# Turning queries by row halves, 32x32 causal masks, a split last feed-forward group and a new order of calls in a two-layer attention kernel

### What does this kernel compute?

```python
x = x + layernorm(attn(layernorm(x)))        # stage a
x = x + layernorm(two_layers(layernorm(x)))  # stage b, f and last
```

### What does the change do?

- Queries are turned by `a_turn_q`: sixteen transposes of 64 rows, the two halves into the two halves of a pair. The keys keep two full transposes (`a_turn_k`). ACT copies 1024 columns of queries and 256 of keys in two calls. `a_turn_back` is cut in the same manner, and `a_o` on DVE has three instructions in place of two.
- `qT_a` has five places, `v_a` five; two places of `qT_a` are the tensors `p_b` and `pT_b` of stage b, whose first two units wait for stage a (`a_p2`).
- Masks are sixteen 32x32 products a call in place of eight of 64x64, each over 32 columns of `nh` heads: they cover the diagonal squares alone. What lies above them is masked by the score products themselves, through seven of the unused contraction rows that POOL sets at the start with 14 memsets.
- `b_scores` uses 64x64 tiles for both kinds of units.
- Nine feed-forward groups: the last two hold one batch (256 columns) each, and so do the last two outputs.
- SP issues the weights of the first layer ahead of all maxima, and the first two value shifts between the maxima.
- All four lists of calls are in another order with other banks.

```diff
-PAIRED = BATCHES // 2
+PAIRED = BATCHES // 2 + 1
+A_BUFS = 5
...
+ load_attention(0)
+ maxima(0)
...
+ maxima(4)
+ windows(0)
+ maxima(5)
+ maxima(6)
+ windows(1)
+ maxima(7)
...
+        def a_turn_q(b, pair, *free):
+            t.wait_ge(S("a_qk"), b + 1)
...
+            w = PARTS // 2
+            for x in range(A_GROUP * TILES):
+                j, n = x // TILES, x % TILES
+                for h in range(2):
+                    r = slice(h * w, (h + 1) * w)
+                    m = t.transpose(full(2 * pair + h)[:, x * w:(x + 1) * w],
+                                    qk_a[r, n, j * A_KV:(j + 1) * A_KV, :].rearrange("p g r -> p (g r)"), ident[r, r])
...
-            t.wait_ge(S("a_st_out"), 3 * k + (2 if u == 0 else 3))
-        if k > 0:
+        if k < BATCH and u == 0:
+            t.wait_ge(S("a_kT_out"), k + 1)
+            t.wait_ge(S("a_qT_out"), k + 1)
+        if k > 0 and u == 0:
             t.wait_ge(ld_m, k * M_LOADS)
...
+            first = w - PARTS if queries else 0
+            for j in range(PARTS // ROWS):
                 for c in range(2):
+                    x = (2 * n + c + j) % A_GROUP
+                    r, o = slice(x * ROWS, (x + 1) * ROWS), slice(j * ROWS, (j + 1) * ROWS)
                     dst = full(banks[2 * n + c]).rearrange("p (h x) -> p h x", h=nh)
+                    m = t.matmul(dst[o, :, first + j * ROWS:first + (j + 1) * ROWS], ident_h[r, r],
+                                 (mask_q if queries else mask_k)[r, :].unsqueeze(1).broadcast_to([ROWS, nh, ROWS]),
+                                 start=False, stop=True, tile_position=(x * ROWS, j * ROWS), skip_group_check=True)
...
+    for i in range(SEQ // ROWS):
+        n, p = i // (PARTS // ROWS), i % (PARTS // ROWS)
+        r = slice(p * ROWS, (p + 1) * ROWS)
+        if i < SEQ // ROWS - 1:
+            m = g.memset(qk_a[r, n, 0:A_HEADS, A_D + 1 + i:A_D + SEQ // ROWS], 1.0)
+        if i > 0:
+            m = g.memset(qk_a[r, n, A_HEADS:A_QK, A_D + i:A_D + i + 1], NEG)
```

The new list of PE begins and ends so:

```diff
+ a_norm_t(0, 3)
+ busy(7, 1, 256)
+ a_proj(0, 4)
+ a_norm_t(1, 6)
+ a_proj(1, 7)
+ busy(5, 3, 256)
+ a_turn_k(0, 4, of("a_rope", 0))
+ a_turn_q(0, 0, ("w_copied", 2, 2), ("w_ready", 2, 2))
+ busy(5, 2, 256)
+ a_quad(0, 0, (3, 5, 6, 0), of("a_xnT_out", 1), of("a_qT_out", 0))
+ busy(2, 2, 256)
+ a_quad(0, 1, (2, 4, 1, 7), of("a_kT_out", 0), of("a_rope", 1))
+ a_quad(0, 2, (6, 3, 0, 5), of("a_mx", 0, 3, 12))
+ a_norm_t(2, 1, of("a_mx", 0, 6, 12))
+ a_turn_k(1, 1, of("a_xnT_out", 2))
+ a_proj(2, 2)
+ a_turn_m(0, 4)
+ a_norm_t(3, 1, of("a_kT_out", 1))
+ a_turn_q(1, 1, of("a_rope", 2), of("a_mx", 0, 9, 12))
+ a_quad(1, 0, (2, 7, 1, 0), of("a_qT_out", 1), of("a_mx", 0, 10, 12), of("a_xnT_out", 3))
+ a_quad(1, 1, (6, 4, 5, 3), of("a_mx", 0, 11, 12), of("a_mT_out", 0))
...
+ f_plain(8, 2, 6)
+ f_down(8, 0, 5, chunk("f_gate", 8, 2))
+ f_down(8, 1, 5)
+ f_down(8, 2, 5)
+ last_t(7, 2, group("f_x", 7))
+ last_t(8, 5, group("f_x", 8))
```

More of the change, by code:

```diff
@@ new lines, in _ @@
+            a_values(1, 3, 2)
+            a_quad(3, 4, (0, 5, 7, 1), of("a_mx", 3, 5, 12), of("a_exp", 2, 6, 12))
+            a_turn_back(1, 1, of("a_ov", 1, 1, 2), of("a_exp", 2, 7, 12))
+            a_quad(3, 5, (0, 7, 4, 6), of("a_mx", 3, 8, 12), of("a_exp", 2, 8, 12))
+            a_turn_o(1, 1, of("a_exp", 2, 9, 12))
+            a_turn_q(5, 1, of("a_o", 1))
+            a_norm_t(6, 4, of("a_exp", 2, 10, 12))
+            a_turn_m(3, 5, of("a_mx", 3, 9, 12))
+            a_values(2, 0, 4, of("a_xnT_out", 6))
@@ new lines, in _ @@
+            a_turn_o(3, 2, of("a_o", 3))
+            a_proj(7, 4)
+            a_turn_k(6, 1, unit("b_v", 2))
+            a_turn_back(4, 1, of("a_oT_out", 3))
+            a_quad(6, 0, (7, 6, 5, 0), unit("b_rot", 2), of("a_ov", 4, 1, 2))
+            a_out(3, 1, of("a_kT_out", 6))
+            a_turn_o(4, 3, of("a_o", 4))
+            b_turn_qk(1, 2, of("a_rope", 7), of("a_exp", 5, 0, 12))
+            a_quad(6, 1, (6, 0, 2, 3), of("a_mx", 6, 1, 12), of("a_exp", 5, 1, 12), of("a_oT_out", 4))
@@ new lines, in _ @@
+            b_v(8, 0, unit("b_v", 7))
+            b_proj(10, 2, of("a_o", 7))
+            b_turn_qk(8, 0, unit("b_v", 8), group("f_y", 0))
+            b_out(2, 3, unit("b_p", 6))
+            b_turn_p(6, 0, unit("b_trT_out", 8))
+            f_back_t(0, 7, unit("b_p", 7))
+            a_turn_o(7, 3, batch("b_x", 2))
+            b_values(6, 1)
+            b_turn_p(7, 0, unit("b_pT_out", 6))
+            a_out(7, 5, unit("b_rot", 10))
+            b_scores(8, 1, unit("b_o", 6), of("a_oT_out", 7))
@@ new lines, in _ @@
+            b_turn_qk(17, 0, group("f_y", 2), batch("b_x", 6))
+            b_v(16, 3, chunk("f_act", 1, 2))
+            f_back_t(2, 5, unit("b_p", 14))
+            b_scores(15, 0, unit("b_trT_out", 17))
+            b_turn_p(14, 1, unit("b_v", 16))
+            f_down(1, 0, 6, unit("b_rot", 19))
+            f_down(1, 1, 6)
+            f_down(1, 2, 6)
+            b_v(17, 2, unit("b_pT_out", 14))
+            b_values(14, 2)
+            f_gated(2, 0, 3)
+            f_gated(2, 1, 1, unit("b_p", 15))
@@ new lines, in _ @@
+            b_v(23, 1, chunk("f_act", 3, 1))
+            b_scores(24, 3, unit("b_rot", 26))
+            b_turn_p(22, 0, chunk("f_act", 3, 2), unit("b_v", 23))
+            f_norm_t(4, 5, unit("b_p", 22))
+            b_values(22, 2)
+            b_out(10, 1, unit("b_pT_out", 22))
+            f_down(3, 0, 0)
+            f_down(3, 1, 0)
+            f_down(3, 2, 0)
+            b_turn_p(23, 2, unit("b_o", 22), group("f_y", 4))
+            f_back_t(4, 1, batch("b_x", 10))
+            b_v(24, 3, unit("b_p", 23))
@@ new lines, in _ @@
+            b_scores(29, 1, chunk("f_gate", 5, 2), group("f_x", 4))
+            b_turn_p(28, 0, unit("b_trT_out", 30))
+            f_plain(5, 0, 4, unit("b_rot", 31))
+            b_out(13, 5)
+            f_plain(5, 1, 4, chunk("f_act", 5, 0))
+            b_values(28, 3)
+            f_norm_t(6, 1, unit("b_pT_out", 28))
+            b_v(30, 5, batch("b_x", 13))
+            f_plain(5, 2, 0)
+            b_turn_p(29, 3, unit("b_o", 28), unit("b_v", 29))
+            last_t(4, 3, unit("b_p", 29))
@@ new lines, in _ @@
+            b_turn_qk(31, 2, chunk("f_act", 5, 1), unit("b_v", 30))
+            b_values(29, 1)
+            f_down(5, 0, 7, unit("b_pT_out", 29))
+            b_scores(30, 2, unit("b_trT_out", 31))
+            f_back_t(6, 6)
+            b_scores(31, 1, unit("b_o", 29), ("last_n", 1, PAIRED - GROUPS))
+            f_down(5, 1, 7)
+            f_down(5, 2, 7)
+            b_v(31, 1, group("f_y", 6))
+            b_out(14, 6, group("f_yT", 6))
+            last_t(5, 7, group("f_x", 5))
+            b_turn_p(30, 0, chunk("f_act", 5, 2), unit("b_v", 31))
```

2484 lines of the change are left out of this document (1212 added, 1272 removed).

### Where does the old version spend its time?

One profiled execution on the slowest core, in us unless ns is written; L12 is line 12 of the kernel. 1 busy time (PEld: TensorE's weight loads), 2 busy tenths in 40 slices (PEclk: granted clock), 3 DMA queues, 4 the chain that ended last, 5 costly groups with the idle time before them and its releaser, 6 DMA issues.

```text
span 503.0 us, 14088 instructions
## 1 busy us (share of the span) xinstructions
PE 467.1 (93%) x5472; PEld 292.8 (58%) x5472; DVE 376.5 (75%) x725; ACT 343.7 (68%) x906; POOL 317.0 (63%) x250
## 2 busy tenths in 40 slices
PE   8879999999999898999799989999999899999992
PEld 6555766675664566756545656655654466556641
DVE  3835684678775986899868796958888879868576
ACT  1135656565567788878886797788674888998632
POOL 2322251445979899779989865868669966564011
PEclk9979999999999989999999989999999999999996
DMA  5022022000001001010000010100010001011002
GB/s 149 2 91 89 7 45 46 4 3 3 4 2 44 3 1 22 3 43 3 1 22 2 22 23 1 24 1 22 3 22 21 20 5 23 2 23 22 2 8 76
DMA packets 13453, 11.43 MB, mean 23 GB/s; under 512 B 4194, under 2 KB 10700, under 8 KB 13388
## 3 DMA queue, kind: packets, MB, share of 16 engines
q1 hardware_dynamic: 13388, 10.54, 8.3%
HBM read 5.16 MB, written 1.05 MB: 12 GB/s over the span
## 4 chain that ended last, share of the span: by engine, by line
PE 71%; ACT 9%; DVE 8%; issue 6%; POOL 5%; DMA 1%; SPq 0%; ACTq 0%; DVEq 0%; POOLq 0%
PE bank L464 10%; PE bank L558 8%; PE bank L679 7%; PE bank L638 5%; ACT bank L1268 5%; PE bank L648 5%; PE bank L567 5%; PE bank L500 4%; PE bank L693 4%; PE bank L619 4%; PE bank L578 3%; PE bank L477 3%; PE bank L596 3%; PE bank L600 2%; POOL r_qk L2346 2%
## 5 line engine op out<-in xcount | busy, mean ns | idle before, releaser
L2346 POOL TENSOR_TENSOR r_qk<-ss,minus_half 128x16 f32<-128x16 f32 x32 | 93.7, 2929 | 2.7
L1268 ACT ACTIVATE bank<-bank,mn_b 128x128 f32<-128x128 f32 x256 | 88.8, 368 | 4.1 <-DVE mn_b L1818 4.0
L2339 POOL TENSOR_TENSOR rc<-rc,rs 128x1024 f32<-128x1024 f32 x32 | 75.5, 2360 | 21.3 <-DVE rs L1810 21.3
L1751 DVE TENSOR_REDUCE mx_a<-bank 128x2 f32<-128x512 f32 (+1 forms) x96 | 61.7, 685 | 32.2 <-PE bank L477 31.8
L1221 ACT ACTIVATE pT_k<-bank 128x512 f32<-128x512 f32 x96 | 52.9, 597 | 38.4 <-PE bank L477 38.4
L558 PE MATMUL bank<-wqkv,xS 128*128 128x512 f32 x128 | 62.6, 612 | 1.7 <-issue 1.1
L464 PE MATMUL bank<-qT_a 32*128 32x128 f32 (+1 forms) x1024 | 57.4, 351 | 6.6 <-DVE mx_a L1751 3.3
L2353 POOL TENSOR_TENSOR rc<-rc,r_qk 128x1024 f32<-128x1024 f32 x32 | 60.8, 1902 | 2.8
L1268 ACT ACTIVATION_READ_ACCUMULATOR bank<-bank,mn_b 128x1 f32 x256 | 60.2, 235 | 0.0
L464 PEld LDWEIGHTS bank<-qT_a 32*128 32x128 f32 x1024 | 41.0, 192 | 19.8 <-issue 9.5
L679 PE MATMUL bank<-yfT,w 128*128 128x512 f32 (+1 forms) x96 | 49.1, 612 | 0.3 <-ACT v_b L1251 0.3
(11 more groups left out here) (125 smaller groups left out, 849.7 us busy)
## 6 DMA issues: line engine op xcount, KB each, us to landing
v_b<-v_b SPq DMA_DIRECT2D x32, 128.0 KB, 2.3
wqkv<-in_L_ffn_wqkv_dram SPq DMA_DIRECT2D x2, 768.0 KB, 4.4
out_dram<-pT_k SPq DMA_DIRECT2D x4, 256.0 KB, 2.4
x_all<-in_L_attn_x_dram SPq DMA_DIRECT2D x1, 768.0 KB, 5.0
w<-in_L_ffn_w_dram SPq DMA_DIRECT2D x2, 341.0 KB
wo<-in_L_ffn_wo_dram SPq DMA_DIRECT2D x2, 256.0 KB, 4.6
const<-consts_dram SPq DMA_DIRECT2D x1, 352.0 KB, 4.5
x_all<-in_L_attn_x_dram SPq DMA_DIRECT2D x1, 256.0 KB, 2.8
```

Source lines behind the costliest of these rows:

```text
L1268: m = s.activation(x, x, ACT.Exp, bias=mn_b[:, qt, c, p:p + 1], scale=-1.0, accum_out=sum_b[:, qt, c, p:p + 1])
L1751: v.tensor_reduce(mx_a[:, qt, h0:h0 + nh], full(src).rearrange("p (h k) -> p h k", h=nh), AX.X, ALU.max).then_inc(S("a_mx"), 1)
L2339: g.tensor_tensor(rc[:, k % 2, :, :], rc[:, k % 2, :, :], rs[:, k % 2, :, :], ALU.add).then_inc(S("b_add"), 1)
L2346: g.tensor_tensor(r_qk[:, n, :], ss[:, n, :], minus_half[:, :], ALU.pow).then_inc(S("b_r"), 1)
```

### How long did it take before?

| | us |
|---|---|
| runs | 502.02, 503.59, 502.34 |
| median | 502.34 |
| profiled execution, its own time | 504.87 |
| its span, first to last instruction | 503.0 |
| PE busy in the span | 467.1 |
| DVE, ACT, POOL busy | 376.5, 343.7, 317.0 |

### Did it help?

New time over old: 0.9716, so faster.

| | before | after |
|---|---|---|
| median of the runs, us | 502.43 (4 runs) | 487.95 (485.40, 486.34, 489.56, 492.14) |
| profiled execution, its own time | 504.87 | 492.14 |
| span, mean granted clock | 503.0, 0.978 | 490.3, 0.979 |

The ratio is 0.9716, with a 95% interval of 0.9639 to 0.9793: faster by 14.5 us where 19.5 was forecast. So the direction was right, the time lies in the range that was given (472 to 497), and the size is 3 to 5 us short. The experiments show that the terms behind the size were wrong by more than that, in two directions. Runs that lie more than 1.5% above the fastest of their kernel, all at a granted clock of 0.973 or less, enter neither the ratios nor the medians of the table of experiments.

The account below looks back on a forecast made before the run. The prediction took PE, busy 93% of the span, as the bound. Turns 3.0 + 3.0, masks 5, scores 1, tail 3.5 and start 4 made 19.5 us, so 483 us from a median of 502.34; range 472 to 497.

Parts of the forecast that it names:

- Turns: PE's query turns and turns back of attention output as 64-row half transposes: gain 3.0 us each.
- masks: PE's masks as sixteen 32x32 products a group, expected to run side by side: gain 5 us.
- scores: PE's local scores, sixteen units with qt 0 on 64x64 tiles: gain 1 us in all (0 to 2).
- rival C: Masks bound by their number, 0.041 us each: they lose 14.7 us, time 502 us, no change seen; chance 0.08.
- D: Masks of one half bank run one after another, 1.08 us a group: slower, 523 us; chance 0.06.
- The step that failed: PE work removed between 50 and 490 us saves nearly as much time, since PE idles only 19 us there.
- Rival B: PE's saved work returns as waits, POOL deciding with DVE behind it where the stages overlap: 496 us; chance 0.14.
- The sign that was set for B: PE idle time from 50 us to the tail grows over 8 us above its 19, POOL or DVE as releaser.
- both engines have a quarter of the span free: Turn back and query copies: slack on DVE and ACT hides DVE's extra a_o instruction and ACT's split copy.
- The order: Rest of the reordered call lists, not costed call by call: 0, with 8 us to either side.
- The tail: After the last product, last group split in two: 11.0 us becomes 7.5, gain 3.5 us (2 to 4.5).
- The start: First batches: reordered calls remove PE gaps of 4.7 us and 2 us of low clock; gain 4 us (0 to 7).

Follow-up runs that it names:

- old_ops: Changed kernel's order, places and split last group, with masks, query turns, turns back and qt 0 scores in old form: 489.61 us, ratio 0.9757 to the kernel before.
- again: The changed kernel without an edit, measured in a second series: 486.81 us, ratio 0.9676 to the kernel before.
- b_forms: Kernel before, in its own order, with small masks, turns back by halves and 64x64 scores for qt 0: 500.70 us, ratio 0.9971.
- pow_after: Changed kernel with POOL's powers cut to one of 32 columns for units 0 to 9 of the second attention: 485.23 us, ratio 0.9685 to before.
- b_m32: Kernel before with only the new 32x32 masks and their padding columns, set by POOL at the start: 504.40 us, ratio 1.0020.
- fill: Changed kernel with twelve more filler products in PE's waits between 21 and 28 us: 487.50 us, ratio 0.9708 to the kernel before.
- ve_stt: Changed kernel with VectorE's addition of epsilon as scalar_tensor_tensor in place of tensor_scalar: 486.65 us, ratio 0.9672 to the kernel before.

### Why was the prediction right in its sign, and where its sum failed?

- *PE's cost of the new forms*: right. Turns 5 us forecast as 6, masks 7.8 as 5, scores 0.7 as 1: 13.6 in all where the sum had 12. For the masks, rivals C and D are out: sixteen take 0.18 or 0.20 us. Twice the columns cost 0.02 us. If the four tiles of a half bank ran one after another, its 256 further columns would have cost an estimated 0.11 us, by the 0.16 us that 384 cost before. The 60 cycles of the Trainium skill, page "TensorEngine Tiling (Array Packing)", section "Performance Considerations", which added up one after another were an estimated 0.40 us a group, do not add up here. One sum of the prediction was off: in rival C, half of the price an instruction is 0.33 us a group, by which the time would be some 487 us, not 492.
- *The step that failed* is the sentence that a microsecond of PE work taken out between 50 and 490 us "should be worth nearly a microsecond, unless another engine is late". It is worth a third or less: 13.6 us of work gave 3 to 4 us in the new order (`old_ops` against `again`), 12 gave some 1.5 in the old (`b_forms`). Rival B had the mechanism, the saved work coming back as waits, and was given 0.14. It looked for them on POOL first, with VectorE behind it, because POOL was nearly full in the stretch where the stages overlap; `pow_after` shows that POOL could lose 16 us without effect, and the list of waits shows VectorE. The sign that was set for B, 8 us more idle time from 50 us to the tail, did not come: it rose by 5, from 19 to 24.2, because the new order took waits out of the same stretch. Against `old_ops`, which idles 16.1 us there, `again` idles 22.2. The cover "both engines have a quarter of the span free" was read for VectorE from the page's average: its slack lies elsewhere than its maxima, which are links of a chain from batch to batch, and elsewhere than `a_o`, for which PE waits 1.5 us in `again` and 0.6 in `old_ops`. What else was lost went, as far as the runs tell, to the lower clock, which the sum knew only as a gain of the start.
- *The order*, "0, with 8 us to either side", was the largest term. `old_ops` keeps all old forms and is 0.0243 faster than before, some 12 us. Taken off this the tail, 3, and the start, 2 us in the profile after and 5 in that of `old_ops` (below), 4 to 7 us remain for order, places and loads. The profiles of `before` and `old_ops` fit that: of 7.7 us of idle PE between 200 and 300 us, 3.6 are left, and of some 14 us at the lower clock ahead of the tail, some 3. Which move of the order did it was not tried.
- *The tail*: 3.1 us, 11.0 to 7.9, for a forecast of 3.5 (2 to 4.5). It is the term that came nearest.
- *The start*: 4 us were forecast. The turn of the second batch's maxima starts at 41.73 us in the first profile after, at 40.11 in `again` and at 38.85 in `old_ops`, where it was 43.92: 2.2, 3.8 and 5.1 us. The wait for the DMA is gone, but one for ScalarE's copy of the queries stands in its place, and the low clock before 40 us, which was to go, is there: in the first profile and in `again` three calls of scores take 2.09 us each. The first of them in the first profile, to be set beside the earlier trace rows:

```profile
29.39 2.09 PE L512 MATMUL bank<-qT_a 32*128 32x256 f32 x16 [1.31 <-ACT qT_a L1261]
```

So the sum came near by luck, because two errors cancelled for the most part: 8 us or more too much for the forms, 4 to 7 too little for the order. In the first series the gain is 14.5 us, in the second, by its ratio, 16, and the intervals don't tell these apart.

### What carries over to other kernels?

An engine that is busy 93% of the span need not be the bound in each stage: before a saving on it is counted, ask of each stage which chain from one round to the next sets its pace, and what share of that chain the engine has. A high busy share may be nothing but an order tuned to fill the waits of such a chain. A cheap way to find the chain is to shorten one engine's work at a time, look for whom the others then wait, and compare the same two instructions in each profile, once it is known how far two profiles of one kernel differ. And to price a change that comes with a new order, run the new order with the old work.

### What did the runs show of the hardware?

**Small masks and the clock.** In the old order the median clock fell from 0.982 to 0.971 when the masks got smaller (`b_m32`; POOL's 14 memsets at the start came with them). In the new order it is 0.985 with the small masks and 0.989 with the old ones, but `pow_after`, which leaves PE's instructions as they are, has 0.988, so this second step shows nothing. Filling PE's waits brought the clock to 0.996 but no time: between 50 and 200 us PE waits some 6.4 us for VectorE in `fill` as in `again`.

**Short additions that last as long as POOL's instruction.** VectorE's addition of epsilon to two or four variances mostly takes 0.17 us, but 0.5 to 1.6 us seven times in `again`, and seven times in `ve_stt`. Each time it ends within 0.03 us of the end of the instruction that POOL was running. VectorE and POOL in `ve_stt`, 115 to 118 us:

```profile
115.97 1.49 DVE L1834 SCALAR_TENSOR_TENSOR ve<-mv 128x2 f32<-128x2 f32 x1
...
115.10 2.35 POOL L2436 TENSOR_TENSOR rc<-rc,rs 128x1024 f32<-128x1024 f32 x1
```

115.97 + 1.49 = 117.46, and 115.10 + 2.35 = 117.45. The Trainium skill, page "SBUF — State Buffer", section "Who interferes with whom", says that VectorE and POOL share a pair of ports, that whoever issues first holds it for the whole instruction, and that a `tensor_scalar` can ask for this pair, as can an instruction with two SBUF inputs beside a POOL instruction that reads SBUF. The trace agrees for both forms, which fits that changing one into the other gained nothing. A form with one input outside these was not tried.
